# Attention and feed-forward on 8 cores: the order of a step's four maxima, of the second projections, and who makes the residual

## The chip, the cores and the metric

The kernel runs on one Trainium2 chip, on 8 cores. Each core does one of the 8 sequences alone; nothing is exchanged. The time of an execution is that of its slowest core, in microseconds, measured on the device.

## The reference

A sequence x is 512 tokens by 512 features. It is rotated in pairs of features (L0), goes through an attention and feed-forward block whose normalisation is scaled and shifted by a timestep (L1), through a small adapter (L2) and a stencil over two dimensions (L3). The change touches the attention part of L1 alone:

```python
x = _ln(src) * (1.0 + scale) + shift          # 512 x 512
q, k, v = x @ Wq + bq, x @ Wk + bk, x @ Wv + bv    # 16 heads of 32
scores = q @ k^T / sqrt(32) + attention_bias   # 16 x 512 x 512, bias from HBM
scores = where(src_mask, -inf, scores)
ctx = softmax(scores) @ v
x = x + (ctx @ Wo + bo)                        # "the residual" is x + bo
h = _ln(x) * g2 + beta2
x = x + gelu(h @ W1 + b1) @ W2 + b2
```

## The kernel before

**Precision.** Products in the projections are made of three: each operand is split in a rounded upper half and a lower half (the rest), and high x high, high x low and low x high are added in PSUM. So a projection of 128 columns is 12 matmuls of 128x512 (4 tiles of features, 3 pairs). ScalarE rounds the upper half out of PSUM (`round_x`, `round_q`, `round_k`), VectorE subtracts it to get the lower (`rest_q`, `rest_k`; for x the lines L535 and L538).

**Steps and units.** 16 heads in 4 groups of 4, 4 tiles of 128 queries: 16 steps. A step has 4 units, one per head: a unit is 128 queries by 512 keys. Unit u is head u % 4 of step u // 4. The bias of a step, 1 MB, is loaded by DMA into a ring of 8 slots; the first 8 are issued by the SP queue, the rest by ScalarE's queue when a slot is free.

**One unit's way.** TensorE makes the scores of all 4 units of a step at once (`scores`, L857; for even units it also adds the mask, L863). GpSimd adds the mask to the bias of every odd unit from unit 3 on (`masked`, L403). VectorE adds the bias, takes the maximum and writes back (`bias_and_max`, L563). ScalarE takes the exponential and its sum (`exponent`, L709). TensorE turns the tile in four transposes into one of two banks (`turn`, L873), ScalarE copies it out for three heads (L718) and VectorE for head 1 (L572). TensorE makes the context of a step (`context`, L889) and then spreads the reciprocals of the sums over partitions (`spread`, L897); `spread` waits for `recip_ready`, which VectorE raises in `join_spoilt` (L589), just ahead of a small scaling, `spoil` (L578).

**What sets the order.** Every engine runs its own queue in the order in which it is written: a loop over slots t, four slots to a step, in which each engine does the part that falls to t: unit t's maximum and exponential, the turning of unit t - 4, in slots 9, 13, ... the context and the spread of the step two before, and in fixed slots the projections of the next group, output products (`output_a`), VectorE's rounding of W1 (`round_w1`, L603) with the rest by VectorE or GpSimd (L335), and the update of x by output products (`new_x1_a`, L612). TensorE's `scores` of step s wait until all four units of step s - 1 have their maximum (`scores_biased`), since they use the same banks.

**Ahead of the loop.** x is normalised, turned into four banks and taken out as upper and lower halves; keys and queries of group 0 are projected, then queries of group 1 (slot -1), then the first scores, then keys of group 1 and the values (slots 0 to 4). Until the residual is made, VectorE holds x in scaled and shifted form from two PSUM banks (`scale_residual`, L509 and L512) that the turning of units 0 and 1 needs; GpSimd then adds bo (L419).

## Time and profile before

| what | value |
|---|---|
| three runs, median | 303.34 us |
| lowest, highest | 301.37, 316.26 us |
| the profiled execution, slowest core | 302.32 us |
| its span, from first to last instruction | 300.5 us |
| spans of the eight cores | 295.2 to 300.5 us |
| TensorE, VectorE, ScalarE, GpSimd busy | 91%, 73%, 49%, 32% of the span |
| first scores, first scores of step 1, of step 15 | 40.42, 56.21, 157.49 us |
| attention block ends, feed-forward block begins | about 183.5 us |

The profiled execution is 1.8 us longer than its span, which is what lies around the first and last instruction. The share of TensorE is a mean over a start with many gaps, a loop with some, and a second half with nearly none. PEclk in a table is the clock that TensorE was granted, 1.00 being 2.4 GHz and 0.50 being 1.2 GHz.

### The profile page before, as it was taken

The page shows a single profiled execution, that of the slowest core. Times are in us where ns is not written, and L with a number is a line of the kernel's source. Part 1 is how long each engine was busy: PE and PEld are TensorE (multiplying, and loading weights), DVE is VectorE, ACT ScalarE, POOL GpSimd, SP SyncE. Part 2 cuts the span into 40 slices and gives each one's busy share as a digit, 9 for nine tenths or more (in the row PEclk, how much of TensorE's full clock was granted, in tenths as well). Part 3 has the DMA queues.
Part 4 walks back from the last instruction along what each step waited for, and adds up shares of the span by engine and source line. Part 5 has one row for each costly group of instructions (what it writes and reads, how often), then busy time and mean ns, then how long its engine had stood idle before and what let it go on. Part 6 is the DMA issues. An engine that isn't in the chain of part 4 may idle for free. (4 is left out here: it accounts for less than half of the span.)

```text
span 300.5 us, 5327 instructions; the slowest of 8 cores (295.2 to 300.5 us)
## 1 busy us (share of the span) xinstructions
PE 274.1 (91%) x1993; PEld 201.7 (67%) x1993; DVE 219.8 (73%) x477; ACT 147.8 (49%) x299; POOL 95.2 (32%) x97
## 2 busy tenths in 40 slices
PE   7995799679897986997999999999999999998994
PEld 7473567457674764654766799888888778786441
DVE  4869549464868797778896971888873898796980
ACT  4578122256866864766888363566662212120212
POOL 1344604970499451200060320000000316254530
PEclk9998799989999997999999999999999999999999
DMA  7999992889778743501303003884408000101104
GB/s 113 372 282 307 290 329 95 264 293 314 231 241 203 205 148 80 202 2 24 119 10 134 0 3 76 270 282 144 138 4 292 22 0 2 36 5 32 38 0 140
DMA packets 20955, 43.16 MB, mean 144 GB/s; under 512 B 1321, under 2 KB 1845, under 8 KB 20802
## 3 DMA queue, kind: packets, MB, share of 16 engines
q1 hardware_dynamic: 16706, 34.43, 36.8%
q10 hardware_dynamic: 4224, 8.39, 9.6%
q8 instruction: 16, 0.26, 0.3%
q14 instruction: 9, 0.07, 0.1%
HBM read 41.74 MB, written 1.05 MB: 142 GB/s over the span
## 5 line engine op out<-in xcount | busy, mean ns | idle before, releaser
L709 ACT ACTIVATE at_probs<-at_probs,at_neg_max 128x512 f32<-128x512 f32 x64 | 46.3, 724 | 22.2 <-DVE at_neg_max L563 22.0
L563 DVE CUSTOM_DVE_ANT_0 at_probs<-shared,at_probs 128x512 f32<-128x512 f32 x48 | 32.8, 682 | 23.1 <-PE shared L863 23.1
L873 PEld LDWEIGHTS at_ps_p<-padded,at_probs 128*128 128x128 f32 x256 | 31.6, 145 | 16.2 <-issue 10.6
L1475 PE MATMUL ff_acc<-weights,ff_act_hi 128*128 128x512 f32 x128 | 42.2, 411 | 0.0
L403 POOL TENSOR_TENSOR at_probs<-at_probs,at_masked_add 128x512 f32<-128x512 f32 x31 | 35.9, 1199 | 19.3 <-DMA at_probs<-in_fside_Bx16xSxS 19.3
L1019 PE MATMUL shared<-h_hi,weights 128*128 128x512 f32 (+1 forms) x152 | 41.2, 357 | 0.3 <-PEq L338 0.3
L873 PE MATMUL at_ps_p<-padded,at_probs 128*128 128x128 f32 x256 | 38.0, 281 | 3.0 <-DVE at_probs_t L572 3.0
L718 ACT COPY at_probs_t<-at_ps_p 128x512 f32<-128x512 f32 x48 | 27.9, 584 | 21.0 <-PE at_ps_p L873 20.8
L1019 PEld LDWEIGHTS shared<-h_hi,weights 128*128 128x128 f32 x152 | 26.9, 188 | 4.6 <-issue 0.5
L825 PE MATMUL at_ps_m<-weights 128*128 128x512 f32 x96 | 29.1, 434 | 0.0
L1475 PEld LDWEIGHTS ff_acc<-weights,ff_act_hi 128*128 128x128 f32 x128 | 23.4, 188 | 6.2 <-issue 1.4
L1019 PE MATMUL shared<-h_lo,weights 128*128 128x512 f32 (+1 forms) x76 | 27.1, 356 | 0.0
L1169 POOL TENSOR_TENSOR x<-x,ff_rows 128x512 f32<-128x512 f32 x4 | 6.3, 1573 | 61.1 <-PE ff_ps_t L1436 61.1
L1475 PE MATMUL ff_acc<-weights,ff_act_lo 128*128 128x512 f32 x64 | 25.3, 395 | 0.0
L335 POOL TENSOR_TENSOR weights<-raw,weights 128x512 fp32r<-128x512 f32 x8 | 10.2, 1280 | 36.6 <-DVE weights L603 36.6
L825 PEld LDWEIGHTS at_ps_m<-weights 128*128 128x128 f32 x96 | 18.2, 204 | 4.2 <-issue 0.8
L1383 ACT ACTIVATE ff_act<-shared,columns 128x512 f32<-128x512 f32 x16 | 11.1, 691 | 19.9 <-PE shared L1019 18.5
L1241 DVE TENSOR_TENSOR ff_act_lo<-ff_act,ff_act_hi 128x512 fp32r<-128x512 f32 x16 | 11.0, 690 | 10.8 <-ACT ff_act_hi L1383 10.7
L825 PE MATMUL at_ps_x<-weights 128*128 128x512 f32 x48 | 13.9, 422 | 4.9 <-DVE weights L538 3.3
L889 PE MATMUL at_ps_x<-at_probs_t,at_v_sb 128*32 128x128 f32 x512 | 17.6, 279 | 0.0
L857 PE MATMUL shared<-at_k_hi,at_q_hi 32*128 32x512 f32 x48 | 8.3, 511 | 9.7 <-DVE at_neg_max L563 9.7
L1019 PEld LDWEIGHTS shared<-h_lo,weights 128*128 128x128 f32 x76 | 14.3, 188 | 2.2
(240 smaller groups left out, 560.6 us busy)
## 6 DMA issues: line engine op xcount, KB each, us to landing
at_probs<-in_fside_Bx16xSxS SPq DMA_DIRECT2D x8, 1024.0 KB, 17.8
at_probs<-in_fside_Bx16xSxS ACTq DMA_DIRECT2D x8, 1024.0 KB, 8.1
raw<-in_L_cond_W SPq DMA_DIRECT2D x6, 1024.0 KB, 6.6
at_w_ada<-in_L_cond_W_ada SPq DMA_DIRECT2D x4, 512.0 KB, 9.5
ff_raw<-in_L_cond_W SPq DMA_DIRECT2D x2, 1024.0 KB, 6.4
x<-in_x SPq DMA_DIRECT2D x2, 512.0 KB, 7.2
at_probs_t<-in_L_cond_Wk SPq DMA_DIRECT2D x1, 1024.0 KB, 13.6
at_ctx_t<-in_L_cond_Wq SPq DMA_DIRECT2D x1, 1024.0 KB, 16.3
```

The source lines that it names most:

```text
L335: ops.tensor_tensor(shared.slot(q, 1)[:, t, :], raw[:, t, :], shared.slot(q, 0)[:, t, :].bitcast(F32), ALU.subtract).then_inc(shared.w1_sp ...
L403: g_.tensor_tensor(tile, tile, masked_add[:, s % T, :], ALU.add).then_inc(bias_masked, 1)
L563: v.tensor_tensor_reduce(tile, ps_s[head][:, :], tile, -1.0, 3.0e38, ALU.add, ALU.min, neg_max[s % 2][:, head:head + 1]).then_inc(scores_b ...
L709: nc.scalar.activation(tile, tile, ACT.Exp, scale=-1.0, bias=neg_max[s % 2][:, head:head + 1], accum_out=sums[s % 2][:, head:head + 1]).th ...
L718: nc.scalar.copy(probs_t[s % 2][:, head, :, :].rearrange("p t k -> p (t k)"), ps_p[u % 2][:, :]).then_inc(turned_taken[u % 2], 1)
L825: product = nc.tensor.matmul(job_bank(n)[:, :], lhs, rhs, start=(k == 0), stop=(k == len(products) - 1))
L873: last = nc.tensor.transpose(ps_p[u % 2][:, t * P:(t + 1) * P], probs[:, u % RING, t * P:(t + 1) * P], ident[:, :])
L889: last = nc.tensor.matmul(ps_ctx[s % 2][head * DH:(head + 1) * DH, :], v_sb[:, t, col:col + DH], probs_t[s % 2][:, head, t, :], start=(t = ...
L1019: last = nc.tensor.matmul(shared.banks[i % SCORE_BANKS][:, tokens], lhs, rhs, start=(k == 0 and tokens.start == 0), stop=(k == len(pairs) ...
L1241: v.tensor_tensor(acts[1][:, i, :], act32[:, i % 2, :], acts[0][:, i, :].bitcast(F32), ALU.subtract).then_inc(act_split, 1)
L1383: nc.scalar.activation(out, ps_f[i % 3][:, :], ACT.Gelu_apprx_sigmoid, bias=columns[:, COL_B1 + i:COL_B1 + i + 1]).then_inc(gelu_made, 1)
L1475: last = nc.tensor.matmul(acc[n % 2][:, :], lhs, rhs, start=(i == 0 and k == 0), stop=(i == FT - 1 and k == 2))
```

## The change

Four things are changed, all in the attention block.

1. **Maxima.** VectorE takes a step's four `bias_and_max` in the first of its four slots, one behind the other, instead of one in each slot.
2. **Second projections.** Group 1's queries are projected behind the first scores and behind group 1's keys, where they stood ahead of the scores; their rounding moves with them. In group 0 the keys come first to the end, with pairs of idle products (`keep_warm`) between the products that wait for a tile of x, and the queries follow in one run. The banks change accordingly.
3. **Lower halves of x.** ScalarE writes shift minus the upper half behind each rounding; VectorE then makes the lower half in one operation out of PSUM instead of two.
4. **Residual.** ScalarE copies the scale and shift rows out of PSUM, and GpSimd makes x * scale + (shift + bo) in nine operations, one between every two mask additions, instead of eight on VectorE and four on GpSimd. SP's wait for it, with the load of Wo, moves behind the loads of biases 5 to 7 and of the experts.

The core of the diff:

```diff
@@ VectorE, start
                 for t in range(DT):
-                    dve.wait_ge(rounded, t + 1)
-                    v.scalar_tensor_tensor(unshifted[:, t, :], job_bank(JOB_X + t)[:, :], cond_cols[:, t:t + 1],
-                                           xt[0][:, t, :].bitcast(F32), ALU.mult, ALU.subtract).then_inc(unshifted_made, 1)
                     dve.wait_ge(unshifted_made, t + 1)
-                    v.tensor_scalar(xt[1][:, t, :], unshifted[:, t, :], cond_cols[:, DT + t:DT + t + 1], None, ALU.add).then_inc(job_taken, 1)
+                    v.scalar_tensor_tensor(xt[1][:, t, :], job_bank(JOB_X + t)[:, :], cond_cols[:, t:t + 1],
+                                           unshifted[:, t, :], ALU.mult, ALU.add).then_inc(job_taken, 1)
@@ ScalarE, start
                     round_x(t)
+                    act.wait_ge(rounded, t + 1)
+                    nc.scalar.activation(unshifted[:, t, :], xt[0][:, t, :].bitcast(F32), ACT.Identity, scale=-1.0,
+                                         bias=cond_cols[:, DT + t:DT + t + 1]).then_inc(unshifted_made, 1)
@@ VectorE, loop
-                    if t < UNITS:
-                        bias_and_max(t)
-                    if t < LAST:
-                        for i in range(t, T if t == LAST - 1 else t + 1):
-                            scale_residual(i)
+                    if t < UNITS and t % GH == 0:
+                        for u in range(t, t + GH):
+                            bias_and_max(u)
@@ GpSimd
+                def residual(n):
+                    if n == 0:
+                        pool.wait_ge(rows_in, 16)
+                        pool.wait_ge(rows_copied, 2)
+                        g_.tensor_tensor(shift_kept, shift_kept, bo, ALU.add).then_inc(residual_chain, 1)
+                        return
+                    t = (n - 1) // 2
+                    pool.wait_ge(residual_chain, n - t)
+                    if n % 2:
+                        pool.wait_ge(job_taken, JOB_X + DT)
+                        g_.tensor_tensor(in_order(unshifted[:, t, :]), x1[:, t, :].rearrange("p (c f) -> p f c", c=4),
+                                         in_order(scale_kept), ALU.mult).then_inc(residual_chain, 1)
+                    else:
+                        g_.tensor_tensor(x1[:, t, :], unshifted[:, t, :], shift_kept, ALU.add).then_inc(residual_made, 1)
@@ TensorE, loop
+                    if t == slot_project(1, 1)[0]:
+                        project(1, 1)
+                        project(0, 1)
```

VectorE in step 2, before. `L563` with a tile is one maximum (the row behind it reads its result out), `L589` the join, `L578` the scaling behind it, `L572` the copy of a turned tile, `L585` the reciprocal.

```order
L563 ISA at_probs,at_neg_max0<-shared0,at_probs 128x512
L563 ISA at_neg_max0 128x1
L589 TENSOR_TENSOR at_recip0<-at_recip0,at_spoilt0 128x4
L578 TENSOR_SCALAR at_spoilt1<-at_neg_max1 128x4
L563 ISA at_probs,at_neg_max0<-shared1,at_probs 128x512
L563 ISA at_neg_max0 128x1
L572 COPY at_probs_t1<-at_ps_p1 128x512
L563 ISA at_probs,at_neg_max0<-shared2,at_probs 128x512
L563 ISA at_neg_max0 128x1
L563 ISA at_probs,at_neg_max0<-at_ps_s3,at_probs 128x512
L563 ISA at_neg_max0 128x1
L585 RECIPROCAL at_recip1<-at_sums1 128x4
```

The same place in the changed kernel, where the lines are `L576`, `L602`, `L591`, `L585` and `L598`:

```order
L576 ISA at_probs,at_neg_max0<-shared0,at_probs 128x512
L576 ISA at_neg_max0 128x1
L576 ISA at_probs,at_neg_max0<-shared1,at_probs 128x512
L576 ISA at_neg_max0 128x1
L576 ISA at_probs,at_neg_max0<-shared2,at_probs 128x512
L576 ISA at_neg_max0 128x1
L576 ISA at_probs,at_neg_max0<-at_ps_s3,at_probs 128x512
L576 ISA at_neg_max0 128x1
L602 TENSOR_TENSOR at_recip0<-at_recip0,at_spoilt0 128x4
L591 TENSOR_SCALAR at_spoilt1<-at_neg_max1 128x4
L585 COPY at_probs_t1<-at_ps_p1 128x512
L598 RECIPROCAL at_recip1<-at_sums1 128x4
```

The join and the scaling, which stood behind the first maximum, stand behind the fourth, and so does the copy.

TensorE before, from the projections of group 0 to the first scores (`L825` products, `L857` scores):

```order
L825 MATMUL at_ps_x<-weights 128x512 x8
L825 MATMUL at_ps_m<-weights 128x512 x12
L825 MATMUL at_ps_x<-weights 128x512 x16
L857 MATMUL shared<-at_k_hi,at_q_hi 128x512 x3
L857 MATMUL at_ps_s<-at_k_hi,at_q_hi 128x512
L857 MATMUL shared<-at_k_lo,at_q_hi 128x512 x3
L857 MATMUL at_ps_s<-at_k_lo,at_q_hi 128x512
L857 MATMUL shared<-at_k_hi,at_q_lo 128x512 x3
L857 MATMUL at_ps_s<-at_k_hi,at_q_lo 128x512
L863 MATMUL shared<-at_masked_add,at_ident_bf 128x512 x3
```

TensorE in the changed kernel, from the low products of the keys on (`L848` products, `L954` idle products, `L880` scores):

```order
L848 MATMUL at_ps_x<-weights 128x512 x5
L954 MATMUL at_ps_s<-padded 128x128 x2
L848 MATMUL at_ps_x<-weights 128x512
L954 MATMUL at_ps_s<-padded 128x128 x2
L848 MATMUL at_ps_m<-weights 128x512 x12
L880 MATMUL shared<-at_k_hi,at_q_hi 128x512 x3
L880 MATMUL at_ps_s<-at_k_hi,at_q_hi 128x512
L880 MATMUL shared<-at_k_lo,at_q_hi 128x512 x3
L880 MATMUL at_ps_s<-at_k_lo,at_q_hi 128x512
L880 MATMUL shared<-at_k_hi,at_q_lo 128x512 x3
L880 MATMUL at_ps_s<-at_k_hi,at_q_lo 128x512
L886 MATMUL shared<-at_masked_add,at_ident_bf 128x512 x3
```

Twelve products fewer stand between the last of group 0 and the scores; they now stand behind them, with the other twelve of group 1. Idle products stand between products of the keys.

GpSimd before, from the last offset of the normalisation on (`L412`, `L414` lower halves of weights, `L419` the addition of bo, `L403` mask additions):

```order
L410 TENSOR_TENSOR at_offset<-at_minus_mean,rstd 128x1
L412 TENSOR_TENSOR weights<-at_probs_t,weights 128x2048
L414 TENSOR_TENSOR weights<-at_probs_t,weights 128x2048
L419 TENSOR_TENSOR x<-x,at_rows 128x512 x4
L403 TENSOR_TENSOR at_probs<-at_probs,at_masked_add 128x512 x10
L335 TENSOR_TENSOR weights<-raw,weights 128x512 x4
```

GpSimd in the changed kernel (`L422`, `L424` weights, `L413` mask additions, `L434`, `L440`, `L443` the residual):

```order
L422 TENSOR_TENSOR weights<-at_probs_t,weights 128x2048
L424 TENSOR_TENSOR weights<-at_probs_t,weights 128x2048
L413 TENSOR_TENSOR at_probs<-at_probs,at_masked_add 128x512
L434 TENSOR_TENSOR at_rows<-at_rows 128x512
L413 TENSOR_TENSOR at_probs<-at_probs,at_masked_add 128x512
L440 TENSOR_TENSOR at_rot<-x,at_rows 128x512
L413 TENSOR_TENSOR at_probs<-at_probs,at_masked_add 128x512
L443 TENSOR_TENSOR x<-at_rot,at_rows 128x512
L413 TENSOR_TENSOR at_probs<-at_probs,at_masked_add 128x512
```

The first mask addition now stands right behind the weights, and residual operations alternate with the next ones.

## Rows read from the trace of the kernel before

**Rows 1.** Waits of TensorE, 38 to 160 us: waiter, whom for, total, times, longest.

```profile
PE shared L857 <- DVE at_neg_max L563: 9.7, 8, 2.6
PE at_ps_p L873 <- DVE at_probs_t L572: 3.0, 2, 1.7
```

**Rows 2.** Busy time by stretch: stretch, us, five engines, PEclk, DMA, GB/s.

```profile
21.00:40.40 19.40, 14.57 (x58) 10.38 (x57) 12.39 (x12) 9.20 (x11) 9.11 (x2) 0.82 0.99 304
56.21:64.12 7.91, 6.21 (x42) 4.61 (x42) 4.88 (x13) 3.93 (x10) 7.91 (x8) 1.00 0.90 292
64.12:72.39 8.27, 8.27 (x79) 6.04 (x79) 3.67 (x14) 5.36 (x16) 1.26 (x2) 0.79 1.01 340
72.39:86.11 13.72, 12.71 (x156) 9.51 (x155) 9.96 (x31) 10.08 (x27) 6.82 (x6) 1.00 0.79 239
86.11:93.19 7.08, 4.84 (x71) 3.42 (x70) 5.74 (x14) 4.49 (x12) 7.08 (x7) 1.00 0.94 285
93.19:99.90 6.71, 6.71 (x79) 4.98 (x79) 5.14 (x15) 5.32 (x15) 5.80 (x6) 1.00 0.71 172
99.90:106.25 6.35, 5.34 (x75) 4.00 (x75) 5.01 (x15) 5.00 (x14) 2.34 (x3) 1.00 0.64 165
106.25:116.29 10.04, 7.49 (x82) 5.53 (x82) 10.04 (x21) 5.16 (x14) 5.42 (x4) 0.99 0.34 106
116.29:124.12 7.83, 7.83 (x75) 5.02 (x76) 4.68 (x17) 4.72 (x13) 0.00 (x0) 0.79 0.81 257
124.12:146.05 21.93, 20.30 (x226) 12.69 (x225) 17.97 (x52) 14.70 (x38) 2.29 (x2) 1.00 0.16 55
146.05:157.49 11.44, 10.92 (x146) 7.54 (x146) 10.55 (x33) 9.47 (x26) 5.11 (x4) 1.00 0.02 5
```

**Rows 3.** VectorE in order of time, step 15: start, us, operation.

```profile
158.82 0.69 DVE L563 CUSTOM_DVE_ANT_0 at_probs<-shared,at_probs 128x512 f32<-128x512 f32 x1 [0.70 <-PE shared L863]
...
159.43 0.16 DVE L589 TENSOR_TENSOR at_recip<-at_recip,at_spoilt 128x4 f32<-128x4 f32 x1
...
160.79 0.68 DVE L563 CUSTOM_DVE_ANT_0 at_probs<-shared,at_probs 128x512 f32<-128x512 f32 x1
...
161.39 0.69 DVE L563 CUSTOM_DVE_ANT_0 at_probs<-at_ps_s,at_probs 128x512 f32<-128x512 f32 x1
```

**Rows 4.** TensorE in order of time, step 15.

```profile
157.49 0.50 PE L857 MATMUL shared<-at_k_hi,at_q_hi 32*128 32x512 f32 x3
...
160.70 0.40 PE L897 MATMUL at_ps_x<-padded,at_recip 128*32 128x128 f32 x8
```

**Rows 5.** VectorE in order of time, step 5.

```profile
88.06 0.86 DVE L589 TENSOR_TENSOR at_recip<-at_recip,at_spoilt 128x4 f32<-128x4 f32 x1
88.85 1.21 DVE L578 TENSOR_SCALAR at_spoilt<-at_neg_max 128x4 f32<-128x4 f32 x1
```

**Rows 6.** ScalarE in order of time, the start.

```profile
20.98 0.76 ACT L754 ACTIVATE weights<-at_ps_m,at_cond_cols 128x512 fp32r<-128x512 f32 x1
...
23.63 1.91 ACT L750 ACTIVATE weights<-at_ctx_t 128x2048 fp32r<-128x2048 f32 x1
...
28.65 0.20 ACT L764 ACTIVATE at_unused<-power 128x1 f32<-128x1 f32 x1
```

**Rows 7.** VectorE in order of time, the start.

```profile
29.44 2.28 DVE L541 SCALAR_TENSOR_TENSOR weights<-at_ctx_t,weights 128x2048 fp32r<-128x2048 f32 x1
```

**Rows 8.** TensorE in order of time, start and step 1.

```profile
37.44 3.06 PE L825 MATMUL at_ps_x<-weights 128*128 128x512 f32 x12 [1.56 <-DVE at_k_lo L521]
...
56.21 0.50 PE L857 MATMUL shared<-at_k_hi,at_q_hi 32*128 32x512 f32 x3 [2.57 <-DVE at_neg_max L563]
```

**Rows 9.** GpSimd in order of time, start to step 2.

```profile
32.94 4.56 POOL L414 TENSOR_TENSOR weights<-at_probs_t,weights 128x2048 fp32r<-128x2048 f32 x1 [7.25 <-DVE weights L543]
...
54.16 11.22 POOL L403 TENSOR_TENSOR at_probs<-at_probs,at_masked_add 128x512 f32<-128x512 f32 x10
```

**Rows 10.** One line's instructions: ns least, median, most; first and last start.

```profile
L509 DVE TENSOR_TENSOR at_rot<-x,at_ps_p x4: 1080/1088/1102, 42.4 to 51.0; 128x512 f32<-128x512 f32 x4
```

More of the change, by code:

```diff
@@ L76 @@
 ENDS = (1, 2, LAST, 0)
[L79 removed]
+JOB_X, JOB_FIRST = 0, T
 JOB_V = T + 4
@@ L106, in slot_project @@
     if g == 1:
-        return range(which - 1, which)
+        return range(0, 1)
     first = g * T * GH - 23 + 7 * which
@@ L651, in _ @@
                         invert(step)
-                    for g in range(1, GROUPS):
+                    if t == slot_taken(1, 1):
+                        rest_k(1)
+                        rest_q(1)
+                    for g in range(2, GROUPS):
                         if t == slot_taken(g, 0):
@@ L765, in _ @@
                 act.wait_ge(chain, 15)
+                round_k(0)
                 round_q(0)
-                round_k(0)
+                nc.scalar.copy(scale_kept, scale_row[:, :]).then_inc(rows_copied, 1)
+                nc.scalar.copy(shift_kept, shift_row[:, :]).then_inc(rows_copied, 1)
                 for t in range(UNITS + TAKE):
-                    for g in range(1, GROUPS):
+                    if t == slot_taken(1, 1):
+                        round_k(1)
+                        round_q(1)
+                    for g in range(2, GROUPS):
                         if t == slot_taken(g, 0):
```

96 lines of the change are left out of this document (51 added, 45 removed).

## Prediction

> **What bounds the kernel now.** I read the waits of TensorE first, then a table of busy time by stage, then single steps in order of time. Only the attention stage is touched; the feed-forward half is the same code, TensorE runs it nearly without a gap, and I take it unchanged. A "step" below runs from one group of score products to the next; there are 16, numbered 0 to 15, and step 0 is preceded by the start (normalising x, first keys and queries).
>
> Between 38 and 160 us TensorE waits 9.7 us for VectorE's maxima and 3.0 us for VectorE's copies of turned probabilities [rows 1]; 2.57 us of it lies ahead of step 1 [rows 8], so some 10 us in the steps behind. The stage table [rows 2] shows which steps: step 5 takes 7.08 us with 4.84 of TensorE work, step 7 6.35 with 5.34, step 8 10.04 with 7.49 while VectorE is busy for all of it. Steps 2, 6 and 9 are TensorE work alone, but in 2 and 9 the granted clock averages 0.79: 0.21 x 8.27 = 1.7 us and 0.21 x 7.83 = 1.6 us are lost to the 1.2 GHz level, and the long waits, 2.5 us each, lie a few us ahead of both. So the loop is TensorE in order, with holes that VectorE's late maxima leave. In the start, TensorE waits for small pieces: the last lower key half delays it by 1.56 us, and then 3.06 us of second projection stand ahead of the first scores [rows 8].
>
> **The start, part by part.** Today ScalarE rounds four x tiles from 20.98 and then the query weights at 23.63; its exponential table is loaded by 28.85 [rows 6]. The change puts a second ScalarE operation behind each rounding. It needs the rounding's result, so a tile takes 0.76 twice with 0.1 of overlap in issue, less than 1.5 us: say 1.47. Four tiles: 5.9 us, query weights at 26.9, table by 32.1, all 3.2 us later. VectorE's second x operation goes. Keys on TensorE: the fourth tile is rounded at 20.98 + 3 x 1.47 + 0.76 = 26.15. Products cost 3.06 / 12 = 0.25 us [rows 8]; the pair of idle products behind several of them I bound by 0.5 (two products of that length; no row shows such a pair). From there come nine products (the fourth tile's own and the eight with a lower half) and five such pairs: 26.15 + 9 x 0.25 + 5 x 0.5 = 30.9. Queries: 12 products, 3.06, to 34.0; their weights' lower half is ready in time (rounded 28.8, split 2.28 [rows 7], 31.1). Keys are rounded at 32.1, long before; ScalarE and VectorE then need 0.7 each for the queries: first scores at **35.4** against 40.42 today (the table of the profile; 37.44 + 3.06 less an overlap [rows 8]).
>
> Behind them, TensorE today works from 40.42 to 53.64 (56.21 less the 2.57 wait [rows 8]), 13.2 us. Now the 3.06 of projection that stood ahead is behind: 16.3, step 1 at **51.7** if nothing waits. What must be ready: unit 3's masked bias on GpSimd. It came at 55.3 [rows 9] because GpSimd did the residual first. Now: lower half of the value weights from about 32.4, 4.56 us [rows 9], to 37, mask addition 1.15, 38.1. Both fit. On the SP queue the loads of biases 0 to 4 stand where they stood; today GpSimd runs through their masks from 54.16 without waiting for one [rows 9], and step 1's is now needed at 53, which no row proves. Biases 5 to 7 no longer stand behind SP's wait for the residual; the load of Wo does, behind them, and is needed only in step 9. Second projections and values alternate two banks, so that a bank is emptied (0.7 + 0.7) while the other fills for 3.06. Start: **-4.5 us** (56.21 to 51.7). Bounds: -5.5 if the idle pairs cost half; -1.5 if the engine is at the 1.2 GHz level while it does the last 12 products, as it is today (0.82 over this stretch [rows 2], 3.5 us lost).
>
> **The residual** costs VectorE 4 x (1.09 + 0.69) less; there TensorE is the bound, so this gives nothing but unit 3's date. On GpSimd nine operations go between nine mask additions of 1.12 [rows 9]. Four read with a stride; VectorE's strided one takes 1.09 [rows 10] against 0.69 for a plain one, so on GpSimd between 1.1 and 2 us. A pair is 2.2 to 3.2 us, two pairs a step of 6.5 or more: unit 3+2n is masked at 38.1 + 2.7n, unit 11 by 49, needed at 61. Hidden; its cover ends at about 6 us for a strided one.
>
> **The four maxima.** Today VectorE's order in a step is: max 0, the small addition that joins the reciprocals, max 1, copy of a turned tile, max 2, max 3 [rows 3]. TensorE's next scores wait for max 3. In the new order all four come first, then the join, then the copy. Two things follow.
>
> First, scores no longer wait for maxima that stand behind weight rounding. They wait for the chain 1.33 (scores to first max [rows 3, 4]) + 4 x 0.61 + join and a small scaling 0.15 + copy 0.65 + last turn 0.5 = 5.1 us, or TensorE's own work if that is longer.
>
> Second, TensorE spreads the reciprocals inside the step, 3.2 us after its start [rows 4], and needs the join. Today the join ends at 159.59 - 157.49 = 2.1 us [rows 3, 4]; now 1.83 later, at **3.95**. A stall of 0.75 us in TensorE's own order, in every step that has no projection or output product ahead of it. With such a product (0.8) arrival is 3.9 to 4.0 and the stall nearly nothing.
>
> Where GpSimd runs mask additions, the join takes 0.86 instead of 0.16 and the scaling 1.21 [rows 5]. Both now lie in the chain. The Trainium skill, SBUF — State Buffer, on who interferes with whom, says that VectorE and GpSimd share a port pair as an exclusive lock held for a whole instruction; taken at its word every join there could cost 1.1 us, which would add about 0.5 us each in steps 2 and 6.
>
> By step, old from [rows 2], new worked out:
> Step 1: 6.21 busy + 0.5 = 6.7 (-1.2).
> Step 2: at full clock it is step 6's 6.7, plus 0.75: 7.5 (-0.8), if its clock fall goes with the wait ahead.
> Steps 3 and 4: 12.71 busy + 0.5 = 13.2 (-0.5).
> Step 5: join at 3.95 + 0.7, scaling 1.2, lower key half 0.7, copy 0.6, turn 0.4: 7.5 (+0.4).
> Step 6: 6.71 + 0.75 + 0.5 join = 8.0 (+1.3).
> Step 7: 5.34 + 0.5 join = 5.9 (-0.5).
> Step 8: rounding now mostly lies behind the maxima: 7.49 + 0.1 = 7.6 (-2.4).
> Step 9: 7.83 - 1.6 clock + 0.7 = 6.9 (-0.9).
> Steps 10 to 12: a projection product there waits for VectorE's update of x, which now follows four maxima; 22.3 (+0.4), from 22.0 to 23.
> Steps 13 and 14: 10.92 + 2 x 0.8 = 12.5 (+1.1).
> Step 15: +0.75.
> Sum of the loop: **-2.4**; bounds -8 (no stall costs) to +3 (both falls stay, and joins at their dearest). With the start -6.9; I take **-6.5**, since such sums forget small waits. The profiled execution took 302.32 us (300.5 of it span): 295.8. The median of the three runs is 1.0 above it and the lowest 1.0 below; I say **296.0**.
>
> **Rivals.**
> (1) The stalls at the spread cost nothing, because TensorE makes them up before the next scores. For: steps 3 and 7 have slack of a full us at their end. Against: steps 6, 13 and 14 are full [rows 2]. Then 7 stalls x 0.75 go: 291. Chance 0.16.
> (2) The clock. Short idles, one in each step, bring falls to 1.2 GHz, each worth 1.7 us [rows 2]. Two, as many as today: 296.0 + 3.4 = 299.4. Against: step 7's and steps 3 and 4's 1.0 us waits left the clock at 1.00 [rows 2]. The Trainium skill, TensorE: Matmul & The Clock Gate, A second HAM failure mode: psum-queue depth-cycling, says that frequent micro-idles make the clock oscillate; by that rule this case would come, and the rows at 1.00 speak against it so far. Chance 0.20.
> (3) The start gains little: the twelve query products run at the lower level, and ScalarE's dearer tiles leave the idle that brings it. 296.0 + 3.0 = 299. For: 0.82 there now. Against: idle products fill half of the gaps. Chance 0.13.
> (4) Slower than before: as (2), in every stalled step. It decides from 6.5 / 1.7 = 4 falls; ten give 296 + 17 = 313. Chance 0.05.
> (5) The residual on GpSimd: a strided operation over 6 us makes masks late in steps 3 and 4; some 5 us, 301. Chance 0.03.
> My forecast, 294 to 297.5, has 0.43.
>
> **How the numbers follow.** Two per cent, about what a measurement of this kernel tells from no change, is 297.3. Faster by more: 0.38 of the forecast, (1) whole, 0.03 each of (2) and (3): 0.60. Slower by more: (4) and a little: 0.06. The rest, 0.34, is within. The range 291 to 300.5 leaves out about 0.2: the lower half of (1), the upper ends of (2), (3), and (4), (5).
>
> **What would show it.** First scores at 35 to 36 and step 1 at 51 to 52.5; VectorE's maxima in fours 0.61 apart; the first spread product of steps 2, 5, 6, 9, 13 and 14 about 4 us behind the step's first score product, with a wait for the join ahead of it; step 8 under 8 us; no wait for maxima ahead of scores; a clock of 1.00 in steps 2 and 9. Wrong, if the spread does not wait, if the clock falls in more than one step, or if ScalarE's x tiles take well over 1.5 us.

## Result: slower by some 2 per cent, and the profile after

| | before | after |
|---|---|---|
| median of six runs each, us | 302.85 | 312.99 |
| lowest, us | 301.37 | 307.19 |
| profiled execution, us | 302.32 | 312.43 |
| time after / before, 95% interval | | 1.0185 [1.0129, 1.024] |

I had forecast 296.0 (291 to 300.5). Some runs of both kernels were disturbed by a lower clock on one die, so the ratio goes by the undisturbed ones (307.19 and 308.73 us for the changed kernel), and the rows below are of core 5 of the changed kernel (span 301.8 us), on the die of cores 4 to 7, which was at rest. The rows of before in front of the prediction are those of its slowest core, core 1.

First the table by step, which answers to [rows 2]. The stretches run from one step's first score product to the next: start, step 0, steps 1, 2, 3+4, 5, 6, 7, 8, 9, 10 to 12, 13+14. Columns: stretch, us, busy time of TensorE, its weight loads, VectorE, ScalarE and GpSimd, granted clock, DMA share, GB/s.

```profile
20.00:34.90 14.90, 13.07 (x92) 11.57 (x90) 8.25 (x9) 13.21 (x17) 7.50 (x2) 1.00 0.94 286
34.90:50.19 15.29, 15.29 (x76) 12.00 (x76) 5.42 (x12) 4.34 (x11) 15.29 (x13) 1.00 1.02 337
50.19:62.39 12.20, 6.59 (x44) 4.91 (x43) 10.48 (x13) 3.30 (x8) 9.82 (x8) 0.83 0.91 259
62.39:70.80 8.41, 8.15 (x81) 5.54 (x80) 3.65 (x13) 5.28 (x14) 0.00 (x0) 0.84 0.98 301
70.80:84.13 13.33, 12.96 (x156) 9.32 (x155) 10.75 (x31) 9.90 (x27) 5.29 (x5) 1.00 0.52 174
84.13:91.57 7.44, 4.96 (x71) 3.36 (x70) 5.67 (x14) 4.91 (x13) 7.44 (x7) 1.00 0.88 282
91.57:99.90 8.33, 6.93 (x81) 4.91 (x80) 5.39 (x13) 5.29 (x14) 8.33 (x9) 1.00 0.41 129
99.90:105.28 5.38, 5.38 (x76) 3.91 (x75) 4.05 (x13) 3.86 (x11) 0.87 (x1) 1.00 0.71 195
105.28:113.75 8.47, 7.60 (x83) 5.43 (x82) 8.44 (x21) 6.13 (x17) 4.60 (x4) 1.00 0.45 126
113.75:121.69 7.94, 6.58 (x75) 4.09 (x74) 6.15 (x18) 4.80 (x13) 1.22 (x2) 1.00 0.76 198
121.69:145.71 24.02, 22.21 (x225) 13.08 (x225) 16.94 (x52) 14.56 (x38) 2.03 (x2) 0.93 0.20 68
145.71:158.20 12.49, 11.30 (x148) 7.45 (x147) 10.54 (x33) 9.63 (x24) 5.32 (x4) 1.00 0.01 1
```

The start is near the forecast: first scores at 34.90 (35.4 said), step 1 at 50.19 (51.7 said), at a clock of 1.00. Step 1 is not: 12.20 us for 6.59 of TensorE work. VectorE seems busy for 10.48 of them. Its rows in order of time, with TensorE's and GpSimd's in the same stretch, say with what:

```profile
53.36 0.69 DVE L576 CUSTOM_DVE_ANT_0 at_probs<-at_ps_s,at_probs 128x512 f32<-128x512 f32 x1
53.97 0.08 DVE L576 DVE_READ_ACCUMULATOR2_ANT at_neg_max<- 128x1 f32 x1
53.97 6.06 DVE L591 TENSOR_SCALAR at_spoilt<-at_neg_max 128x4 f32<-128x4 f32 x1
59.95 0.68 DVE L565 TENSOR_TENSOR at_v_sb<-at_ps_m,at_rows 128x512 f32<-128x512 f32 x1
60.55 0.68 DVE L585 COPY at_probs_t<-at_ps_p 128x512 f32<-128x512 f32 x1
```

```profile
54.72 1.04 PE L896 MATMUL at_ps_p<-padded,at_probs 128*128 128x128 f32 x8
61.37 1.09 PE L896 MATMUL at_ps_p<-padded,at_probs 128*128 128x128 f32 x4 [5.61 <-DVE at_probs_t L585]
62.39 0.80 PE L880 MATMUL shared<-at_k_hi,at_q_hi 32*128 32x512 f32 x3
```

```profile
53.93 1.17 POOL L413 TENSOR_TENSOR at_probs<-at_probs,at_masked_add 128x512 f32<-128x512 f32 x1
55.05 1.52 POOL L440 TENSOR_TENSOR at_rot<-x,at_rows 128x512 f32<-128x512 f32 x1
56.53 1.15 POOL L413 TENSOR_TENSOR at_probs<-at_probs,at_masked_add 128x512 f32<-128x512 f32 x1
57.64 1.26 POOL L443 TENSOR_TENSOR x<-at_rot,at_rows 128x512 f32<-128x512 f32 x1
58.86 1.15 POOL L413 TENSOR_TENSOR at_probs<-at_probs,at_masked_add 128x512 f32<-128x512 f32 x1
```

The scaling of 128x4, 0.16 us of work elsewhere, takes 6.06 us. It ends at 60.03. A "string" below is a row of GpSimd operations in which each begins as the one before it ends; this one has run since 31.95 (masks and residual from 36.47), and its last operation ends at 60.01. Four times in between one GpSimd operation ends and the next begins, and the scaling does not get in; this is called "shut out" below. Behind it on VectorE stand the last value tile and the copy of a turned tile; for that copy TensorE's turn waits 5.61 us. From 58.3 to 65.2 us the clock is at the 1.2 GHz level, in the wait and in the first part of step 2 (0.83 and 0.84 in the table). All eight cores show it: 6.06 to 6.10 us, step 1 12.2 us. On cores 2 and 3 the join met the same fate in step 6 (4.05 us, step 6 13.9 us, against 8.3 on the five cores where nothing was shut out and the clock stayed up); here core 2, with TensorE's wait for it:

```profile
99.90 4.05 DVE L602 TENSOR_TENSOR at_recip<-at_recip,at_spoilt 128x4 f32<-128x4 f32 x1
104.01 0.55 PE L920 MATMUL at_ps_x<-padded,at_recip 128*32 128x128 f32 x8 [4.46 <-DVE at_recip L602]
```

Last TensorE's waits from 38 to 160 us, the view of [rows 1]. The 9.7 us for maxima are gone, as the change meant; what stands in their place is the copy behind the scaling, the join in eight steps, and once ScalarE's exponential:

```profile
PE at_ps_p L896 <- DVE at_probs_t L585: 6.2, 2, 5.6
PE at_ps_x L920 <- DVE at_recip L602: 6.1, 8, 1.4
PE at_ps_p L896 <- ACT at_probs L723: 1.4, 1, 1.4
PE at_ps_m L848 <- DVE x L625: 1.1, 2, 0.9
```

### The profile page after: what moved, and what is told of

It is laid out like the page before. It is cut to its first block and busy times, and to the rows that moved or that the text cites. A ratio compares the mean times of both kernels' runs of the same rounds, so it can differ in the third digit from the quotient of the medians.

```text
span 310.6 us, 5379 instructions; the slowest of 8 cores (299.7 to 310.6 us)
## 1 busy us (share of the span) xinstructions
PE 277.1 (89%) x2010; PEld 205.1 (66%) x2025; DVE 214.1 (69%) x465; ACT 151.8 (49%) x305; POOL 102.7 (33%) x102
## 5 line engine op out<-in xcount | busy, mean ns | idle before, releaser
L576 DVE CUSTOM_DVE_ANT_0 at_probs<-shared,at_probs 128x512 f32<-128x512 f32 x48 | 30.6, 686 | 27.0 <-remote 23.7
L896 PE MATMUL at_ps_p<-padded,at_probs 128*128 128x128 f32 x256 | 39.2, 286 | 7.7 <-DVE at_probs_t L585 6.3
L413 POOL TENSOR_TENSOR at_probs<-at_probs,at_masked_add 128x512 f32<-128x512 f32 x31 | 36.4, 1201 | 19.2 <-DMA at_probs<-in_fside_Bx16xSxS 19.2
L848 PE MATMUL at_ps_m<-weights 128*128 128x512 f32 x96 | 28.0, 421 | 0.0
L848 PEld LDWEIGHTS at_ps_m<-weights 128*128 128x128 f32 x96 | 17.4, 197 | 3.5 <-issue 0.9
L848 PE MATMUL at_ps_m<-at_wo,at_ctx_t 128*128 128x512 f32 x28 | 15.4, 632 | 1.6 <-DVE x L625 0.9
L954 PE MATMUL at_ps_s<-padded 128*128 128x128 f32 x102 | 15.3, 299 | 1.6 <-POOL eps L399 1.6
L954 PEld LDWEIGHTS at_ps_s<-padded 128*128 128x128 f32 x102 | 14.8, 214 | 2.4 <-POOL eps L399 1.6
```

What stands on the lines that cost most here:

```text
L413: g_.tensor_tensor(tile, tile, masked_add[:, s % T, :], ALU.add).then_inc(bias_masked, 1)
L576: v.tensor_tensor_reduce(tile, ps_s[head][:, :], tile, -1.0, 3.0e38, ALU.add, ALU.min, neg_max[s % 2][:, head:head + 1]).then_inc(scores_b ...
L848: product = nc.tensor.matmul(job_bank(n)[:, :], lhs, rhs, start=(k == 0), stop=(k == len(products) - 1))
L896: last = nc.tensor.transpose(ps_p[u % 2][:, t * P:(t + 1) * P], probs[:, u % RING, t * P:(t + 1) * P], ident[:, :])
L954: nc.tensor.matmul(ps_s[GH - 1][:, 0:P], ident[:, :], ident[:, :], start=True, stop=True)
```

## Experiments

Steps are compared below by their mean over the eight cores of one profiled execution each: from the first score product of a step to that of the next, with the start of step 0 ahead and the start of step 15 at the end (worked out from TensorE's rows). Cores 2 and 3 of the changed kernel, with the join shut out, weigh on its mean: on cores 4 to 7 alone its step 15 starts at 156.8.

```
kernel                 starts |  s0   s1   s2   s3   s4   s5   s6   s7   s8   s9  s10  s11  s12  s13  s14 | s15 at
before                   40.4  15.8  9.1  7.3  6.3  7.4  6.4  7.0  6.6  8.5  6.9  7.5  8.2  6.3  6.0  5.4   155.2
after                    36.1  15.3 12.2  8.6  5.4  8.0  7.5  9.8  5.4  8.4  7.7  7.5  8.5  7.2  6.2  6.2   159.9
e1 old maxima            36.1  15.3 12.9  8.6  6.3  7.4  6.9  6.8  6.7  7.9  6.3  7.5  8.2  6.3  6.0  5.4   154.7
e2 only maxima           40.3  15.8  7.7  7.5  5.4  8.0  7.3  8.6  5.5  8.8  7.7  7.5  8.4  7.0  6.2  6.2   158.0
e3 gaps                  35.6  15.3  6.9  8.3  5.4  7.5  6.7  8.0  5.5  9.0  7.7  7.5  8.3  6.8  6.2  6.2   151.1
e4 join first            35.7  15.3 12.2  8.3  5.3  7.4  6.9  8.6  5.7  8.8  8.2  7.5  8.2  6.7  5.4  6.5   156.7
f1 gaps, old maxima      35.6  15.3  7.9  7.5  6.3  7.4  5.3  6.7  6.7  9.3  6.3  7.5  8.2  6.3  6.1  5.4   147.9
f2 before with gaps      40.9  15.8  8.3  7.5  6.3  7.4  5.3  6.7  6.7  9.2  6.7  7.5  8.2  6.3  6.1  5.4   154.3
g1 residual spaced       36.6  15.3  7.9  7.5  6.3  7.4  6.7  6.7  6.8  8.3  6.3  7.5  8.2  6.3  6.0  5.4   149.2
h1 mixed                 34.9  15.3  7.9  7.5  5.4  7.4  6.1  6.7  6.3  9.3  6.3  7.5  8.2  6.3  6.1  5.4   146.7
```

**e1, the maxima in their old order.**

```diff
-                    if t < UNITS and t % GH == 0:
-                        for u in range(t, t + GH):
-                            bias_and_max(u)
+                    if t < UNITS:
+                        bias_and_max(t)
```

> The changed kernel with one maximum a slot again; its start and the residual on GpSimd stay. Theory A (VectorE's small scaling of 128x4 is shut out while GpSimd's string of mask additions and residual operations runs without a break): the scaling of step 1 still falls into the string, takes some 6 us until the string ends near 60, and three maxima now stand behind it; step 1 takes 12 us or more, the whole 306 to 311. Theory B (the loss is made by four maxima in a row, which puts the join and the copies late in every step): the loss goes, the start's gain of 5 us stays, 297 to 299. Theory C (residual operations make masks late): step 1 as in A, but TensorE's wait is on a mask addition and not on VectorE.

1.0034 [0.9989, 1.0078] against the kernel before, profiled 303.44 us. The scaling comes one to two us earlier in the string and is out for longer, on core 5:

```profile
54.73 7.91 DVE L591 TENSOR_SCALAR at_spoilt<-at_neg_max 128x4 f32<-128x4 f32 x1
```

It takes 7.90 to 7.91 us on all eight cores, and step 1 12.9. Theory A's step 1 came out, but not its total: the time fell by 1.5 per cent, since the steps from 6 on are back near their old lengths. So A is not the whole of it: the order of the maxima costs time of its own. B as the only cause is refuted, since step 1 still swallows the gain of the start. C falls too: TensorE's wait in step 1 is on VectorE.

**e2, only the maxima** (the kernel before, four in a row from step 1 on).

```diff
-                    if t < UNITS:
-                        bias_and_max(t)
+                    if t < GH:
+                        bias_and_max(t)
+                    elif t < UNITS and t % GH == 0:
+                        for u in range(t, t + GH):
+                            bias_and_max(u)
```

> The kernel before with nothing but four maxima in a row, from step 1 on (step 0 keeps one a slot, as the residual on VectorE stands between them). Theory A: nothing makes GpSimd's string longer than it was; a small operation is shut out for 3 to 4 us at most once or twice; 299 to 304. Theory B: some 5 us slower than before, 307 to 309, with waits of 0.7 us or more for the join ahead of the spread of reciprocals in half of the steps. Theory C: as A.

1.0218 [1.006, 1.0376], profiled 306.94 us. Nearer to B's number than to A's, with a wide interval. Step 1 is short (7.7), no scaling is shut out there, and still step 15 starts at 158.0 in place of 155.2. The waits of TensorE on core 5:

```profile
PE at_ps_x L900 <- DVE at_recip L589: 7.3, 10, 1.3
PE shared L860 <- DVE at_neg_max L563: 2.6, 1, 2.6
PE at_ps_p L876 <- DVE at_probs_t L572: 1.6, 3, 0.6
```

Ten waits for the join, 7.3 us, have replaced those for maxima (the 2.6 left stand ahead of step 1, where this kernel keeps the old start).

**e3, gaps.** GpSimd waits for the end of what it did last.

```diff
                     masked(u)
+                    pool.wait_ge(bias_masked, n + 1)
                     if n <= 2 * T:
                         residual(n)
+                        if n % 2 == 0 and n:
+                            pool.wait_ge(residual_made, n // 2)
+                        else:
+                            pool.wait_ge(residual_chain, n - n // 2 + (n == 0))
```

> The changed kernel, with GpSimd waiting for the end of its own last operation behind every mask addition and every residual operation, so that its string has a gap of some 0.05 to 0.1 us between any two. Theory A: the scaling of step 1 takes 1.3 us at most, step 1 takes 7 to 8 us in place of 12.2, and step 2's clock stays at full: 301 to 303. Theory B: no change against the changed kernel, 307 to 309. Theory C: the gaps make the string 1 to 2 us longer, and the time goes up by as much: 308 to 311.

0.9905 [0.9858, 0.9953], profiled 299.69 us: 2.7 per cent below the changed kernel. The scaling on core 5, in the middle of the same operations:

```profile
55.19 1.30 DVE L596 TENSOR_SCALAR at_spoilt<-at_neg_max 128x4 f32<-128x4 f32 x1
```

It takes 1.24 to 1.31 us on all cores, step 1 6.9, step 6 8.0, and step 15 starts 8.8 us earlier than in the changed kernel: 0.5 of it the start, 5.3 step 1, 1.8 step 6, the rest small. On cores 4 to 7 alone it is 5.8 us, most of it step 1. The same work on the same engines, with pauses of some 0.1 us added, is faster. This separates A from B and C.

**e4, the join ahead of the maxima.**

```diff
                 for t in range(last_steps):
+                    step = t // GH - 1
+                    if t % GH == 0 and 1 <= step <= STEPS:
+                        join_spoilt(step - 1)
                     if t < UNITS and t % GH == 0:
...
-                    if t % GH == 0 and 1 <= step <= STEPS:
-                        join_spoilt(step - 1)
```

> The changed kernel with the join ahead of the four maxima, from step 2 on; step 1 has no join. Theory A: step 1 keeps its 12.2 us; the join meets the strings of masks in steps 5 to 7, and where it is shut out four maxima now wait with it; 306 to 310. Theory B: the spread of reciprocals waits no more, which takes 0.75 us off some seven steps: 302 to 304. Theory C: no change, 307 to 309.

1.0133 [1.0019, 1.0247], median of four runs 306.16 us, profiled 308.52. Step 1 12.2 us, as A said. In the steps behind it gains, as B said (step 4 0.6, step 13 0.8, step 6 at 6.7 to 6.8 on four cores), but on cores 2 and 4 the scaling, now alone behind the maxima, was shut out in step 6 for 5.18 and 6.07 us.

**f1, gaps and the old order of maxima** (the edits of e3 and e1 together).

> The changed kernel with two edits: GpSimd waits for the end of its own last operation behind each mask addition and residual operation, and VectorE takes one maximum a slot again. The two losses seen so far are taken to add up: the scaling shut out in step 1 (12.9 us without gaps and with single maxima) and the longer steps 5, 6, 9, 13 and 15 under four maxima in a row. Theory A and B together: step 1 some 7 us, step 2 6.7 to 7 at full clock, the others as with single maxima; some 6 us below the run with single maxima alone, 296 to 298, 2 per cent below the kernel before. If the order of maxima cost nothing by itself: no faster than the kernel with gaps alone, 298 to 300.

0.9779 [0.9671, 0.9887], profiled 296.88 us. Each of the two edits gains beside the other: 147.9 at step 15, 3.2 us below e3 and 6.8 below e1. They do not quite add up: alone they take 8.8 and 5.2 us off the changed kernel, together 12.0. Step 1 took 7.9, above the 7 said, since a maximum there waits for the last value tile.

**f2, gaps in the kernel before** (behind each mask addition).

> The kernel before with nothing but the gaps between GpSimd's mask additions. There the small instructions waited 0.4 to 1.2 us in steps 1, 5 and 6, and 3.85 us once on one core. Theory A: the 3.85 us can't occur, the short waits stay; 0 to 1 us faster, 301 to 302.5. If gaps did something else for the time as well (a better clock, an earlier mask): over 2 us faster, below 300.

0.9967 [0.993, 1.0003]. The interval reaches past 1: gaps by themselves give nothing clear there. f1 and f2 differ only in the changed start and the residual: 154.3 less 147.9, 6.4 us, is what parts 2 to 4 of the change are worth once nothing is shut out.

**f3 and f4, another form of the two small instructions**, in the changed kernel and in e1.

```diff
-                    v.tensor_scalar(spoilt[s % 2][:, :], neg_max[s % 2][:, :], 1.0e10, 0.0, ALU.mult, ALU.mult).then_inc(recip_made, 1)
+                    v.scalar_tensor_tensor(spoilt[s % 2][:, :], neg_max[s % 2][:, :], 1.0e10, zeros[:, :], ALU.mult, ALU.mult).then_inc(recip_made, 1)
...
-                    v.tensor_tensor(recip[s % 2][:, :], recip[s % 2][:, :], spoilt[s % 2][:, :], ALU.add).then_inc(recip_ready, 1)
+                    v.scalar_tensor_tensor(recip[s % 2][:, :], recip[s % 2][:, :], 1.0, spoilt[s % 2][:, :], ALU.mult, ALU.add).then_inc(recip_ready, 1)
```

The zeros are a new tile.

> The changed kernel, GpSimd's string without gaps, with the scaling and the join of 128x4 each in another form of VectorE instruction (scalar_tensor_tensor in place of tensor_scalar and tensor_tensor, the same values, a tile of zeros as the second operand of the scaling). In the traces so far the reciprocal of 128x4, the copies from PSUM and the maxima never took longer inside a string of GpSimd, while tensor_scalar, tensor_tensor and the rounding copy between SBUF operands did. Theory A1 (the lock hits only some forms): the scaling takes 0.2 us in the middle of the string, step 1 6.3 to 7 us, the whole 298 to 301. Theory A2 (whatever reads and writes SBUF alone waits): the scaling takes 6 us as before, 306 to 309.

> The same other form of both small instructions, with one maximum a slot again, no gaps on GpSimd. Theory A1: 294 to 297, and no small instruction of VectorE over 0.3 us anywhere. Theory A2: 12.9 us in step 1 again, 302 to 304.

1.0251 [1.0135, 1.0366] and 0.9994 [0.9948, 1.0041]: A1 falls. f3 on core 5:

```profile
54.08 6.06 DVE L596 SCALAR_TENSOR_TENSOR at_spoilt<-at_neg_max,at_zeros 128x4 f32<-128x4 f32 x1
```

But A2 as I put it is too wide as well: the reciprocal reads and writes SBUF alone, and it took 0.16 to 0.17 us while GpSimd was at work (36 times in the changed kernel, 42 in f3). What was held up had two inputs from SBUF, or was a tensor_scalar or a rounding copy between SBUF tiles; the maxima, the value tiles and the copies of turned tiles, each with an input from PSUM, never were. The Trainium skill, SBUF — State Buffer, on who interferes with whom, draws just this line: an instruction of VectorE with two SBUF inputs, or one in a two-port mode (tensor_scalar, copy, cast), contends with GpSimd (the first with an instruction of GpSimd that reads SBUF); any other with at most one SBUF input does not. These traces agree: 6.06 us for both forms of the scaling, 0.16 to 0.17 for the reciprocal.

**g1, the residual apart from the masks**, in e1's kernel, no gaps.

```diff
                 for u in ON_POOL:
                     if u == W1_FIRST_REST:
+                        for n in range(2 * T + 1):
+                            pool.wait_ge(scores_biased, GH + 1 + n)
+                            residual(n)
                         rest_w1(pool, nc.gpsimd, 0)
                     masked(u)
-                    if n <= 2 * T:
-                        residual(n)
```

> The changed kernel with one maximum a slot, and GpSimd's residual taken out of the string of masks: the first masks run through in one piece and end near 48 us, before the scaling of step 1 is due; then each of the nine residual operations waits for one more maximum (the first for the fifth), so that each stands alone between 51 and 68 us. No gaps are added to the masks. Theory A (what counts is an unbroken string at the moment when a small instruction comes): the scaling of step 1 takes 1.6 us at most, step 1 some 8 us, 294 to 298, as with gaps. Rival: the gain of the run with gaps and single maxima came of something else, such as later masks: 302 to 304.

0.985 [0.9808, 0.9893], profiled 298.07 us. Step 1 7.9 us, no small instruction over 1.34. The order in time was not quite the one meant: on core 5 the last masks waited for their biases and ended at 56, and six of the residual operations came in pairs without a gap. So it is not the gaps that speed anything up; the long string's absence does.

**g2, plain operations in the residual's place; g3, half the gaps.**

```diff
-                    pool.wait_ge(residual_chain, n - t)
+                    if n == 1:
+                        pool.wait_ge(residual_chain, 1)
+                        pool.wait_ge(job_taken, JOB_X + DT)
                     if n % 2:
-                        pool.wait_ge(job_taken, JOB_X + DT)
-                        g_.tensor_tensor(in_order(unshifted[:, t, :]), x1[:, t, :].rearrange("p (c f) -> p f c", c=4),
-                                         in_order(scale_kept), ALU.mult).then_inc(residual_chain, 1)
+                        g_.tensor_tensor(unshifted[:, t, :], shift_kept, bo, ALU.add).then_inc(residual_chain, 1)
                     else:
-                        g_.tensor_tensor(x1[:, t, :], unshifted[:, t, :], shift_kept, ALU.add).then_inc(residual_made, 1)
+                        g_.tensor_tensor(x1[:, t, :], shift_kept, bo, ALU.add).then_inc(residual_made, 1)
```

```diff
                     masked(u)
+                    pool.wait_ge(bias_masked, n + 1)
                     if n <= 2 * T:
                         residual(n)
```

> The changed kernel with the residual's operations but the first replaced by plain additions of two rows, which read nothing with a stride, need nothing of each other and wait for nothing of their own. The scaling of the residual is left out. It asks what in GpSimd's string keeps the scaling of step 1 out over several ends of operations, while strings of masks alone mostly let it in at the next end. Theory A (an unbroken string as such): still some 5 to 6 us, to the end of the string. Theory E (the strided operations, or the waits between them): 1.3 us at most, step 1 about 7 us.

> The changed kernel with a gap behind each mask addition but none between a residual operation and the mask addition behind it, so that GpSimd's string is cut into pieces of two operations, 2.4 to 2.7 us. Theory A: the scaling of step 1 takes up to 2.7 us, until the end of the piece, and step 1 under 9 us. If the small instruction got in at any end of an operation where GpSimd's next one is not ready: the same. If gaps worked only because GpSimd as a whole became slower or later: 6 us still.

Profiled 309.27 and 300.31 us, too few runs for an interval; g2 leaves the residual out. The scaling on core 5, g2 and then g3:

```profile
53.51 5.03 DVE L591 TENSOR_SCALAR at_spoilt<-at_neg_max 128x4 f32<-128x4 f32 x1
```

```profile
55.66 0.85 DVE L592 TENSOR_SCALAR at_spoilt<-at_neg_max 128x4 f32<-128x4 f32 x1
```

g2: 5.03 to 5.10 us on all cores, to the end of the string. Neither the stride nor the chain of waits is needed; theory E falls. g3: 0.85 to 0.92 us on all cores, until the end of the residual operation, not of the piece of two: the next mask had no wait ahead of it there. So an unbroken string is not the exact rule either; a wait now and then was enough to let the small instruction in even at an end without one.

**h2 and h3, strings of one form**, in the changed kernel, no gaps: h2 has the residual's additions in the form of the mask's, h3 first ten masks and then nine plain additions in a row. Both leave the residual out.

The core of h2, behind the first operation (the waits are thinned as in g2):

```diff
                     if n % 2:
-                        pool.wait_ge(job_taken, JOB_X + DT)
-                        g_.tensor_tensor(in_order(unshifted[:, t, :]), x1[:, t, :].rearrange("p (c f) -> p f c", c=4),
-                                         in_order(scale_kept), ALU.mult).then_inc(residual_chain, 1)
+                        g_.tensor_tensor(unshifted[:, t, :], shift_kept, masked_add[:, t, :], ALU.add).then_inc(residual_chain, 1)
                     else:
-                        g_.tensor_tensor(x1[:, t, :], unshifted[:, t, :], shift_kept, ALU.add).then_inc(residual_made, 1)
+                        pool.wait_ge(residual_chain, n - t)
+                        g_.tensor_tensor(unshifted[:, t, :], shift_kept, masked_add[:, t, :], ALU.add).then_inc(residual_made, 1)
```

The order in h3, whose operations are those of g2:

```diff
-                for n, u in enumerate(ON_POOL):
+                for u in ON_POOL:
                     if u == W1_FIRST_REST:
+                        for n in range(2 * T + 1):
+                            residual(n)
                         rest_w1(pool, nc.gpsimd, 0)
                     masked(u)
-                    if n <= 2 * T:
-                        residual(n)
```

> The changed kernel, all of the residual's operations but the first replaced by additions of the very form of the mask additions (float32 row plus the bfloat16 mask, 128x512), without a gap. The residual is left out. Theory E1 (GpSimd going from one form of operation to another keeps the lock): the string now looks like one of masks alone, in which the small instructions mostly came in at the next end, so the scaling of step 1 takes 1.2 us at most, step 1 about 7 us. Theory A (any unbroken string as such): 5 us again.

> The changed kernel with plain additions in the residual's place (the scaling of the residual is left out), and the order turned: ten mask additions in a row until some 48 us, then the nine plain additions in a row, which all have one form, until some 60 us, with no gaps. The scaling of step 1 comes at 53 to 54 us, in the middle of the nine. Theory A: 5 to 6 us, until their end. Theory E1: 1.3 us at most.

Profiled 312.37 and 310.92 us, not comparable in time, since the residual is left out. In h2 the scaling was shut out to the string's end on the six cores where it came before that (4.01 to 4.06 us). On core 5:

```profile
56.90 4.02 DVE L592 TENSOR_SCALAR at_spoilt<-at_neg_max 128x4 f32<-128x4 f32 x1
```

E1 falls: a change of form is not needed for it. In h3 the nine additions began later than I meant (on core 5 at 55.6 us, behind masks that waited for their biases), so the scaling of step 1 took 1.3 us at most. In step 2 the nine were under way, and eight cores went two ways: on five of them the join or the scaling was out for 3.8 to 5.7 us, to the end, on three for at most 1.3. On core 0:

```profile
60.20 4.33 DVE L602 TENSOR_TENSOR at_recip<-at_recip,at_spoilt 128x4 f32<-128x4 f32 x1
```

**h1, four maxima only in steps 3 and 7**, in f1's kernel.

```diff
-                    if t < UNITS:
-                        bias_and_max(t)
+                    if t < UNITS and t // GH in (3, 7):
+                        if t % GH == 0:
+                            for u in range(t, t + GH):
+                                bias_and_max(u)
+                    elif t < UNITS:
+                        bias_and_max(t)
```

> The changed kernel with gaps on GpSimd, one maximum a slot, but four in a row in steps 3 and 7, where the runs with four maxima took 5.4 us against 6.3 and 6.7. If the gains stand alone: 0.9 and 1.3 us less, some 2 us below the run with gaps and single maxima, 293 to 295. Rival: the step behind pays it back (step 4 took 0.6 us more under four maxima, step 8 up to 1 more): 295 to 297.

0.9782 [0.9718, 0.9847], profiled 293.42 us. Step 3 gains 0.9 us and step 4 pays nothing; step 7 gains 0.4 where 1.3 were said, and step 5 loses 0.8. Of the 1.2 us at step 15, 0.7 is the start, which the edit doesn't touch, and the ratio doesn't tell the two kernels apart; the rival was nearer, as to what the edit is worth, though step 5 pays and not step 4 or 8. Why step 5 pays stays open. f1 and h1 are 2.2 per cent faster than the kernel before, and some 4 faster than the changed one.

## Why the prediction was wrong, step by step

**The start came out, in part by two errors that offset each other.** -4.5 said for step 1's date; it is -4.9 on core 5 (50.19 against 55.12 on the same core of before) and -4.9 on the mean of eight, inside the bounds. The first scores come at 36.1 on the mean, 0.7 later than said, and step 0 takes 15.3 us where 16.3 were said. ScalarE's tiles follow each other by 1.42 (1.47 said), and the twelve query products ran at full clock.

**The step that failed is "Step 1: 6.21 busy + 0.5 = 6.7".** It took 12.2; with the scaling let in (e3) it took 6.9, so the rest of the term was well sized. I had the contention in hand, for steps 5 and 6, and took its price from rows of the kernel before, 0.86 for the join and 1.21 for the scaling [rows 5], and even the dearer reading that I weighed, 1.1 us for each join, is one GpSimd operation. The change makes GpSimd's string run from 36.5 to 60.0 through the whole of step 1, and there the price is the distance to the string's end: 6.06, 7.91, 5.03, 4.02 us in four kernels. In [rows 9] a string of ten masks covers step 1 too, and the scaling there took 0.54 on core 1 and at most 1.09 on any core, so nothing in that step warned:

```profile
58.15 0.54 DVE L578 TENSOR_SCALAR at_spoilt<-at_neg_max 128x4 f32<-128x4 f32 x1
```

One row did, on core 5 of the kernel before, which the prediction, made from core 1, does not use: the join of step 6,

```profile
94.10 3.85 DVE L589 TENSOR_TENSOR at_recip<-at_recip,at_spoilt 128x4 f32<-128x4 f32 x1
```

which ends at 97.95 with the string (97.93). The residual, which I called hidden, was hidden as to the masks' dates; what it cost was the length of the string. Taking the shut-outs away (e3) is worth 8.8 us at step 15, 5.8 on cores 4 to 7 alone.

**"Sum of the loop: -2.4" failed as well**, by its own terms and apart from the shut-outs. From step 1 to step 15 the changed kernel takes 9.6 us more than the kernel before on the mean, where the dearest bound was +3; with the shut-outs taken away (e3) still 1.2 more. e2 has nothing but the four maxima, and its step 15 comes 2.8 us later, not earlier; e3 against f1 gives 3.2. The mechanism was the one that I named: on core 5 the spread of step 13 starts 4.00 us behind the step's first score (3.95 said) and waits 0.60 (0.75 said):

```profile
145.71 0.51 PE L880 MATMUL shared<-at_k_hi,at_q_hi 32*128 32x512 f32 x3
...
149.71 0.42 PE L920 MATMUL at_ps_x<-padded,at_recip 128*32 128x128 f32 x8 [0.60 <-DVE at_recip L602]
```

It comes in eight steps with 6.1 us in all on core 5, against seven times 0.75. What was off is the credit side, steps 2, 8 and 9, to which the sum gives -0.8, -2.4 and -0.9. Their old lengths, 8.27, 10.04 and 7.83, are those of core 1 of the kernel before, and high ones: the means of its eight cores are 7.3, 8.5 and 6.9, and most of that credit was not there to be had. The new lengths, 7.5, 7.6 and 6.9 said, are 8.3, 9.0 and 7.7 with gaps (e3) and 8.6, 8.4 and 7.7 without. In step 2 of e3, TensorE's wait for the join is 1.4 us on core 5 and not 0.75, as the join there takes 0.94. Step 8 did fall to 7.5 on three cores of the changed kernel; on the other five it takes 8.5 to 9.4. On core 5 a rounding copy that takes 1.39 us stands ahead of the four maxima, and TensorE then waits 0.87 for the join behind them:

```profile
106.28 1.39 DVE L616 CAST weights<-raw 128x512 fp32r<-128x512 f32 x1
107.59 0.68 DVE L576 CUSTOM_DVE_ANT_0 at_probs<-shared,at_probs 128x512 f32<-128x512 f32 x1
...
110.24 0.42 PE L920 MATMUL at_ps_x<-padded,at_recip 128*32 128x128 f32 x8 [0.87 <-DVE at_recip L602]
110.78 0.42 DVE L616 CAST weights<-raw 128x512 fp32r<-128x512 f32 x1
112.31 1.39 DVE L616 CAST weights<-raw 128x512 fp32r<-128x512 f32 x1
```

The same copy costs 1.39 twice, while GpSimd is at work (105.87 to 108.69 and from 111.97), and 0.42 at 110.78, while it is idle. Steps 3+4 (13.2 said, 13.4 on the mean), 5 (7.5, 7.5), 7 (5.9, 5.4), 10 to 12 (22.3; 23.1, without the shut-outs 22.6) and 13+14 (12.5, 12.5) were near.

**The rivals.** (1), stalls that cost nothing, is refuted by e2. (2), the clock, came in two ways. On every core it fell in step 1, around the wait of 5.6 us for the shut-out scaling, while on all cores of e3 it is 1.00 there. And on some cores it fell around waits of at most 1.5 us: on core 5 of the changed kernel for 3.4 us at 136.8, behind waits of 0.6 and 0.9 (0.93 for steps 10 to 12), and on cores 3 and 7 of e2, where nothing was shut out in step 1, from 91.0 to 97.8, around these two waits:

```profile
88.92 0.43 PE L900 MATMUL at_ps_x<-padded,at_recip 128*32 128x128 f32 x8 [1.01 <-DVE at_recip L589]
91.39 1.09 PE L876 MATMUL at_ps_p<-padded,at_probs 128*128 128x128 f32 x4 [1.45 <-ACT at_probs L712]
```

```profile
91.00:97.80 6.80, 6.41 (x50) 4.49 (x54) 3.67 (x13) 3.46 (x10) 6.80 (x8) 0.50 0.58 189
```

(Both of core 3 of e2.) On core 5 of e2 the clock stayed at 1.00 in these steps. The Trainium skill, TensorE: Matmul & The Clock Gate, A second HAM failure mode: psum-queue depth-cycling, has frequent micro-idles make the clock oscillate; these traces show such falls on some cores and not on others. (3), a small gain of the start, did not come: the clock was 1.00 through it. (4), a slower kernel by clock falls in every stalled step, gives nearly the measured time for a wrong reason: steps 3 to 9 ran at 1.00 on core 5, though five of them hold a wait for the join of 0.4 to 1.4 us. (5), late masks, did not happen: step 1's TensorE wait is on VectorE.

## What to carry to other kernels

An operation moved to GpSimd because it is idle there has a price that its own duration doesn't show: it can join its neighbours into one long string, and then a tiny VectorE instruction between SBUF tiles (two inputs, a tensor_scalar or a rounding copy) can wait for the string's end, with all that is queued behind it. Look in the trace for small instructions whose duration is far above their usual one and that end where a GpSimd operation ends, on every core and not on the slowest alone; break the string with a wait on its own last operation, or spread it out. And where instructions are grouped to end one wait, list who stood between them: here the join, which the next stage of TensorE needed in the middle of the step.

## What the runs showed of the hardware that I had not expected

- A waiting VectorE instruction can miss several ends of GpSimd operations in a row. In the seven kernels in which residual or plain additions alternate with masks without gaps, the scaling of step 1 that came inside the string was shut out to its end in 54 of 54 cases (4.0 to 8.5 us). With pauses of some 0.1 us between operations (in g3 behind the masks alone), 162 joins and scalings over 0.4 us were counted in five kernels, and none took over 1.31.
- In the mask strings from 70 us on, without gaps, it seldom happens: of 360 joins and scalings over 0.4 us in eleven kernels 342 took at most 1.24 us, and 18 took 1.6 to 6.1. It falls on other cores in other kernels and makes those cores later; what decides is not known.
- What lets an instruction in at one end and not at another stays open. A string shuts it out without the stride or the waits between the residual's operations (g2) and without a change of form (h2), and it can get in at an end without a gap (g3).
- The same rounding copy of 128x512 takes 0.42 us with GpSimd idle and 1.39 with it at work.
